# Attention of a hybrid block: scores and maxima ahead of the token projections, the first batch's weighted values by column quarters, the shift sums by additions

## The chip, the cores and the metric

The kernel runs on one core of one Trainium2 chip. Its time is device microseconds from the first to the last instruction of one execution on that core, as the median of several executions. TensorE multiplies (PE in the profile; PEld is its loading of weights), VectorE (DVE) works element by element and reduces, ScalarE (ACT) evaluates functions and copies, GpSimd (POOL) works element by element, SyncE (SP) issues DMAs. Each has a queue of its own in program order, and they wait for one another by semaphores only.

## What is computed

The block takes x of shape (16, 256, 128) through four layers, each on a layer norm of x and each added to x: attention with windows, a mixture of experts, a layer whose weights are trained in passing, and the mixture again. The change lies in the first layer:

```python
windows = [max(4, 128 // 2**h) for h in range(16)]
qk = x @ Wqk + bqk; q, k = split(qk); v = k           # 16 heads of 8 columns
mask = (j <= i) & (j > i - windows[h])
att = softmax(where(mask, q @ k.T / sqrt(8), -inf))
gates = softmax(x @ Wgate + bgate)                    # one per token and head
y = ((att @ v) * gates[..., None]).reshape(Bx, Tx, C) @ Wproj + bproj
x = x + y
```

Heads 0 to 4 have windows of 128, 64, 32, 16 and 8 tokens (the wide heads). Heads 5 to 15 see four tokens each (the narrow heads).

## The kernel before

The 16 batches go through in 8 pairs (numbered 0 to 7 here), one after the other, each pair through all four layers. A pair is 4 chunks: a chunk is 128 tokens of one batch where attention works, k = 0, 1 the first batch, k = 2, 3 the second. The order on each engine is the order in which the code is written for it, so the function `attention` stands five times, once for each engine. Loops over pairs are unrolled.

For the wide heads TensorE makes keys and queries of all tokens (L593, L594); DVE spreads the first batch's keys by head (L1233, semaphore `kw_ready`) and ACT the second's (L1001, `kw2_ready`). `scores(b)` adds the mask and the products in PSUM banks 0 to 3 (L585, L632). `maxima(b)` takes each row's maximum (L1240 to L1244); `lowered(b)` transposes the maxima (L645), writes the mask of the transposed scores (L585 on `bandT`) and, once `max_row(b)` has subtracted the maxima from the queries (L1250), makes the lowered scores transposed (L655, L660). ACT's `wide_probs(b)` takes their exponentials (L995) into `probT`. `weighted(b)` multiplies with the values: a block of 128x128 probabilities is the stationary side and the 9 columns of a head (8 values and a column of ones for the sum) are the moving side, 15 products for a batch, in banks 5 and 6. `wide_finish` divides and multiplies with the gates (L1300 to L1302).

For the narrow heads `by_token(k)` makes four shifted keys, the wide values, gate logits and queries of a chunk's tokens (L605, L607, `tok_ps`); ACT copies them to `token` (L990, `tok_ready`); POOL adds the bias of the queries and multiplies queries with the four keys (L1543, L1544, `qk_ready`); DVE sums over the 8 columns (`narrow_scores`, L1255). `gates` makes the gates and the wide values (L1264 writes `values`, `v_ready`; L1270 ends it, `gate_ready`). `narrow_maxima`, an exponential on ACT (L1011) and `narrow_weights` make the narrow weights; POOL multiplies them with the shifted values, one instruction for a batch (L1554, `weights_ready`), and DVE's `narrow_out(b)` sums the four shifts and the gated bias in one reduction over a strided axis (L1292).

At the end PE transposes the heads (`out_transposed`, L707), ACT copies them, PE multiplies with Wproj (L731), and DVE adds x + bproj, which POOL has put in `xb` at the head of its `attention` (L1538). In pairs 1 to 7 that POOL instruction waits until the DMA of the pair before has read `xb` (semaphore `x_out`), and what POOL does for the tokens stands behind it. `keep_clock(bank, times)` is a stand-in product of 512 columns with no use of its result (L540).

Of the kernel before, what the change touches and what calls it, by code (L numbers as in the profile page):

```python
# [8 lines left out]
P = 128  # L9
# [5 lines left out]
WIDE = 5  # L15
# [72 lines left out]
def hybrid_block(nc, t, out, layers="ABCD"):  # L88
# [45 lines left out]
    values = sb("values", [P, 4, WIDE, HD + 1])  # L134
# [32 lines left out]
    heads_outT = rg("A", PT)  # L167
    xb = rg("A", CHUNKS * CH)
# [285 lines left out]
    with nc.Block() as block:  # L454
        @block.gpsimd
        def _(pool):
            pool.memset(xpad[:, :, 0:NARROW - 1], 0.0)
            pool.memset(rowmax, 0.0)
            pool.memset(values, 1.0)
# [12 lines left out]
        sT_ps probT_ready pv_ps heads_ready outT_ps outT_ready proj_ps x_new  # L472
# [15 lines left out]
    for l, L in enumerate(layers):  # L488
# [7 lines left out]
        "weights_ready": 2, "narrow_out": 2, "s_ps": 2, "max_ready": 2, "maxT_ps": 2, "maxT_ready": 2, "sT_ps": 4, "probT_ready": 4, "pv_ps": 3,  # L496
# [23 lines left out]
    with nc.Block() as block:  # L520
# [15 lines left out]
        def _(pe):  # L536
# [51 lines left out]
            def attention():  # L588
# [84 lines left out]

                def weighted(b):

                    o = PS[:, 5:7, 0:WIDE * (HD + 1)].rearrange("p k (h d) -> p k h d", h=WIDE)
                    if b:
                        pe.wait_ge(S["heads_ready"], at("heads_ready", 1))

                    def old(h, k):  # L680
                        a = (512 + h * TOKENS if h < 4 else 3 * 512 + P) + k * P
                        return pe.matmul(o[:, k, h, :], probT[:, a:a + P], values[:, 2 * b, h, :], start=h == 0, stop=k == 0,  # L682
                                         skip_group_check=True)

                    def own(h):
                        a = h * P if h < 4 else 3 * 512
                        return pe.matmul(o[:, 1, h, :], probT[:, a:a + P], values[:, 2 * b + 1, h, :], start=False, stop=True,
                                         skip_group_check=True)
# [9 lines left out]
                    if b:  # L698
                        last.then_inc(S["pv_ps"], 1)
# [262 lines left out]
        def _(act):  # L962
# [21 lines left out]
            def attention():  # L984
# [13 lines left out]
                by_token(0)  # L998
# [5 lines left out]
                by_token(1)  # L1004
                by_token(2)
# [3 lines left out]
                act.activation(gn, gl, ACT.Exp).then_inc(S["gate_exp"], 1)  # L1009
                act.wait_ge(S["narrow_arg"], at("narrow_arg", 1))  # L1010
# [144 lines left out]
        def _(dve):  # L1155
# [74 lines left out]
            def attention():  # L1230
# [64 lines left out]
                def wide_finish(b, k, count):  # L1295

                    part = slice(2 * b + k.start, 2 * b + k.stop)
                    o = PS[:, 5 + k.start:5 + k.stop, 0:WIDE * (HD + 1)].rearrange("p k (h d) -> p k h d", h=WIDE)
                    dve.wait_ge(S["pv_ps"], at("pv_ps", count))
# [18 lines left out]
                narrow_out(0)  # L1318
                narrow_out(1)
                wide_finish(1, slice(0, 1), 2)  # L1320
                wide_finish(1, slice(1, 2), 3)
# [203 lines left out]
        def _(pool):  # L1525
# [7 lines left out]
            def attention():  # L1533

                pool.wait_ge(S["xn_ready"], at("xn_ready", CHUNKS))
                if turn[0]:
                    pool.wait_ge(x_out, 32 * turn[0])
                pool.tensor_tensor(xb4, x, bproj_rep.unsqueeze(1).to_broadcast([P, CHUNKS, CH]),  # L1538
                                   ALU.add).then_inc(S["xb_ready"], 1)

                for k in range(4):
# [4 lines left out]
                                       token[:, k, TOK - NC:TOK].unsqueeze(1).to_broadcast([P, NARROW, NC]), ALU.mult).then_inc(S["qk_ready"], 1)  # L1546
                pool.wait_ge(S["gate_ready"], at("gate_ready", 1))
# [92 lines left out]
```

## Time and profile before

| | us |
|---|---|
| median of 3 runs | 1550.1 (1546.16 to 1555.1) |
| the profiled execution | 1552.63 |
| its span, first to last instruction | 1550.8 |
| PE busy | 1427.9 (92% of the span) |
| DVE busy | 1103.3 (71%) |
| ACT, POOL busy | 681.1 (44%), 398.6 (26%) |
| mean granted clock of TensorE | 0.96 |

The span is eight times the same work behind some 64 us of loading. PE is the engine in the chain of waits for 80% of the span. A PE that is busy is not a PE at its peak: the granted clock is 1.00 (2.4 GHz) or 0.50 (1.2 GHz), and a stretch at 0.50 takes up to twice as long for the same rows. So the stage that the change touches is read twice, for who waits for whom, and for the clock that was granted in it.

### The profile page before, as it was taken

How to read it: one execution, taken by the hardware profiler on the slowest of the kernel's cores; microseconds unless marked ns; L12 is line 12 of the kernel's file. 1: busy time of each engine (PE TensorE's matmuls, PEld its weight loads, DVE VectorE, ACT ScalarE, POOL GpSimd, SP SyncE). 2: the span in 40 equal slices, each digit the busy share in tenths (PEclk: the TensorE clock that was granted, in tenths of full speed). 3: DMA queues.
4: the chain of work that ended last, by engine and by line, in shares of the span. 5: the costliest groups of instructions: out<-in, count | busy, mean ns of one | idle time of the engine just before them, and what ended most of it. 6: DMA issues, size and time to landing. Idle time of an engine off the chain costs nothing.

```text
span 1550.8 us, 27308 instructions
## 1 busy us (share of the span) xinstructions
PE 1427.9 (92%) x10597; PEld 1002.0 (65%) x10597; DVE 1103.3 (71%) x3058; ACT 681.1 (44%) x1263; POOL 398.6 (26%) x585
## 2 busy tenths in 40 slices
PE   3499989999899998999999998999989999899998
PEld 2276666666676666766667666676667666676665
DVE  3767876669656796568766787676876679656785
ACT  3234543345433653336543454434543355433652
POOL 2021421125120350204412143112422035020340
PEclk9699999899989999899998999989999999989999
DMA  6000000000000000000000000000000000000000
GB/s 207 7 1 1 2 8 8 1 1 1 8 8 1 1 1 8 8 1 1 2 15 1 1 2 8 8 1 1 2 8 8 0 1 2 8 8 1 1 2 7
DMA packets 21424, 13.96 MB, mean 9 GB/s; under 512 B 8080, under 2 KB 20160, under 8 KB 21296
## 3 DMA queue, kind: packets, MB, share of 16 engines
q1 hardware_dynamic: 17136, 7.30, 1.8%
q10 hardware_dynamic: 3664, 3.55, 0.7%
q8 instruction: 84, 1.38, 0.4%
q0 software_dynamic: 496, 1.37, 0.2%
q14 instruction: 44, 0.36, 0.1%
HBM read 10.11 MB, written 2.10 MB: 8 GB/s over the span
## 4 chain that ended last, share of the span: by engine, by line
PE 80%; DVE 8%; ACT 3%; issue 1%; DMA 1%; POOL 1%; SPq 0%; POOLq 0%
PE PS L763 10%; PE PS L578 9%; PE PS L842 7%; PE PS L580 7%; PE PS L579 6%; PE PS L837 6%; PE PS L893 4%; PE PS L540 3%; PE PS L872 3%; PE PS L682 2%; PE PS L882 2%; PE PS L754 2%; PE PS L821 2%; PE PS L585 2%; PE PS L660 1%
## 5 line engine op out<-in xcount | busy, mean ns | idle before, releaser
L763 PE MATMUL PS<-wdT,region 128*128 128x128 f32 x1152 | 163.7, 286 | 12.1 <-DVE region L1420 9.0
L763 PEld LDWEIGHTS PS<-wdT,region 128*128 128x128 f32 x1152 | 138.7, 191 | 48.7 <-DVE region L1420 20.6
L842 PEld LDWEIGHTS PS<-Wst,region 128*64 128x64 f32 x1792 | 95.5, 136 | 84.9 <-issue 42.5
L1027 ACT ACTIVATE region<-PS 128x512 f32<-128x512 f32 x144 | 86.1, 598 | 140.1 <-PE PS L580 139.9
L1420 DVE TENSOR_TENSOR region<-region,PS 128x512 f32<-128x512 f32 x128 | 87.9, 687 | 63.1 <-PE PS L754 63.1
L842 PE MATMUL PS<-Wst,region 128*64 128x128 f32 x1792 | 122.6, 279 | 0.0
L1063 ACT ACTIVATE region<-PS 128x512 f32<-128x512 f32 x128 | 76.4, 597 | 100.4 <-PE PS L842 100.3
L1412 DVE TENSOR_TENSOR region<-region,PS 128x512 f32<-128x512 f32 x144 | 97.9, 680 | 28.4 <-ACT region L1027 27.1
L1584 POOL TENSOR_TENSOR region<-region,s 128x512 f32<-128x512 f32 x64 | 66.7, 1043 | 196.8 <-DVE s L1487 196.8
L1449 DVE TENSOR_REDUCE var<-region 128x8 f32<-128x512 f32 x128 | 86.9, 679 | 42.0 <-ACT region L1063 42.0
L837 PE MATMUL PS<-Est,sum 128*128 128x512 f32 x224 | 115.1, 596 | 0.0
L1057 ACT ACTIVATE Wst<-PS 64x512 f32<-64x512 f32 x128 | 75.7, 591 | 45.7 <-PE PS L872 42.9
L1594 POOL TENSOR_TENSOR Est<-Est,region 128x512 f32<-128x512 f32 x64 | 82.0, 1281 | 40.3 <-DVE region L1500 40.3
L1047 ACT ACTIVATE region<-PS 128x512 f32<-128x512 f32 x128 | 75.5, 596 | 26.0 <-PE PS L580 19.8
L893 PE MATMUL PS<-wo,outT 128*128 128x128 f32 x512 | 73.2, 288 | 11.7 <-ACT outT L1047 11.7
L893 PEld LDWEIGHTS PS<-wo,outT 128*128 128x128 f32 x512 | 64.7, 198 | 18.5 <-ACT outT L1047 15.8
L540 PE MATMUL PS<-band,identb 128*128 128x512 bf16 x249 | 70.1, 423 | 6.4 <-PEq L454 6.4
L1574 POOL TENSOR_TENSOR x<-x,beo_rep 128x512 f32<-128x512 f32 x8 | 10.1, 1269 | 249.2 <-DVE xn L1187 249.2
L1538 POOL TENSOR_TENSOR region<-x,bproj_rep 128x512 f32<-128x512 f32 x8 | 10.1, 1262 | 236.0 <-DMA out<-region 229.8
L578 PE MATMUL PS<-xnT,wgT 128*128 128x512 f32 x144 | 66.2, 460 | 2.7
L1588 POOL TENSOR_TENSOR region<-region,ra 128x512 f32<-128x512 f32 x64 | 66.7, 1042 | 5.0
L1600 POOL TENSOR_TENSOR region<-x,xn 128x512 f32<-128x512 f32 x16 | 20.3, 1266 | 175.1 <-DVE xn L1187 175.1
(300 smaller groups left out, 3465.6 us busy)
## 6 DMA issues: line engine op xcount, KB each, us to landing
x<-L_attn_a_x SPq DMA_DIRECT2D x16, 128.0 KB, 2.8
out<-region SPq DMA_DIRECT2D x16, 128.0 KB, 2.5
region<-L_attn_b_wq ACTq DMA_DIRECT2D x1, 512.0 KB, 5.2
region<-L_ffn_Wg SPq DMA_DIRECT2D x1, 512.0 KB, 5.7
region<-L_ffn_Wu SPq DMA_DIRECT2D x1, 512.0 KB, 14.2
region<-L_attn_b_wk ACTq DMA_DIRECT2D x1, 512.0 KB, 7.4
region<-L_ffn_Wd SPq DMA_DIRECT2D x1, 512.0 KB, 19.3
region<-L_attn_b_wv ACTq DMA_DIRECT2D x1, 512.0 KB, 10.0
```

Of the source, the lines that this page charges most:

```text
L540: pe.matmul(PS[:, bank, :], identb, band[:, 0:512], start=True, stop=True)
L578: pe.matmul(o, lhs[:, 0], rhs[:, 0], start=start, stop=False)
L579: pe.matmul(o, lhs[:, 1], rhs[:, 0], start=False, stop=False)
L580: return pe.matmul(o, lhs[:, 0], rhs[:, 1], start=False, stop=True)
L763: last = pe.matmul(PS[:, 0, c * P:(c + 1) * P], hid[k][:, c * P:(c + 1) * P], wdT[:, order[k], :], start=(k == 0 and c == 0), stop=(k == B ...
L837: pe.matmul(o, sum64, Est[:, half(n)], start=True, stop=False, skip_group_check=True)
L842: last = pe.matmul(o[b * CHUNK:(b + 1) * CHUNK, h * P:(h + 1) * P], xT[:, hp, a:a + CHUNK], Wst[:, b, hp, :], start=False, stop=True, skip ...
L893: last = pe.matmul(o[:, 0:CH], outT[:, h, :], wo[:, h, :], start=(h == k and not first and n != LAST), stop=(h == k + 3 and n != LAST - 1))
L1027: act.activation(sg[k % 3], PS[:, 2 + k % 2, :], ACT.Silu).then_inc(S["sg_ready"], 1)
L1412: dve.tensor_tensor(hid[k], sg[k % 3], PS[:, 4 + k % 2, :], ALU.mult).then_inc(S["t_done"], 1)
L1420: dve.tensor_tensor(hid[k], hid[k], PS[:, 6 + k % 2, :], ALU.mult).then_inc(S["hid_ready"], 1)
L1449: dve.reduce_sum(col(dst, n), heads(src), AX.X).then_inc(S[ready], 1)
```

## The change

On PE, DVE and ACT the first batch's scores (and maxima) move ahead of the products by token. POOL's addition into `xb` moves from the head of its `attention` behind the four products of queries and keys. The first batch's weighted values get a function of their own: the values, padded to 32 columns, are the stationary side and 256 columns of probabilities move; the heads stand in column quarters of the array (PSUM partitions 0, 32, 64, 96, the fifth head in the first quarter again). The result lies transposed, so ACT copies it to a new tile `wideT` and PE transposes it back to bank 7 (`turned`), behind the second batch's `lowered`. Stand-in products are added at two places. On DVE the last narrow scores move ahead of the second maxima, `wide_finish(0)` behind `narrow_weights`, and `narrow_out` becomes three additions, each waiting for the one before.

```diff
-    values = sb("values", [P, 4, WIDE, HD + 1])
+    values = sb("values", [P, 4, WIDE, 32])
...
+                def weighted_by_rows(b):
+                    def parts(heads):
+                        o = [PS[h % 4 * 32:h % 4 * 32 + 32, 5, h // 4 * TOKENS:(h // 4 + 1) * TOKENS] for h in range(WIDE)]
+                        for h in heads:
+                            old = 512 + h * TOKENS if h < 4 else 3 * 512 + P
+                            pe.matmul(o[h], values[:, 2 * b, h, :], probT[:, old:old + TOKENS], start=h < 4, stop=False,
+                                      skip_group_check=True)
+                        for h in heads:
+                            own = h * P if h < 4 else 3 * 512
+                            last = pe.matmul(o[h][:, P:TOKENS], values[:, 2 * b + 1, h, :], probT[:, own:own + P], start=False, stop=True,
+                                             skip_group_check=True)
+                        return last
...
+                    parts((0, 1))
...
+                    parts((2, 3, 4)).then_inc(S["pv_ps"], 1)
+                def turned():
+                    pe.wait_ge(S["wideT_ready"], at("wideT_ready", 1))
+                    for k in range(2):
+                        a = k * WIDE * 32
+                        pe.transpose(PS[:, 7, a:a + P], wideT[:, k * P:(k + 1) * P], ident)
+                        last = pe.transpose(PS[:, 7, a + P:a + WIDE * 32], wideT[0:32, (2 + k) * P:(3 + k) * P], ident[0:32, 0:32])
+                    last.then_inc(S["turned"], 1)
...
-                by_token(0)
                 scores(0)
-                by_token(1)
-                by_token(2)
+                for k in range(3):
+                    by_token(k)
                 lowered(0)
                 by_token(3)
                 scores(1)
...
-                weighted(0)
+                weighted_by_rows(0)
+                keep_clock(4, 4)
                 lowered(1)
+                turned()
+                keep_clock(4, 2)
                 weighted(1)
+                pe.wait_ge(S["heads_ready"], at("heads_ready", 1))
...
+                act.wait_ge(S["pv_ps"], at("pv_ps", 1))
+                act.activation(wideT[:, 0:TOKENS], PS[:, 5, 0:TOKENS], ACT.Copy)
+                act.activation(wideT[0:32, TOKENS:PT], PS[0:32, 5, TOKENS:PT], ACT.Copy).then_inc(S["wideT_ready"], 1)
                 act.wait_ge(S["narrow_arg"], at("narrow_arg", 1))
...
-                    dve.reduce_sum(heads_out[:, 2 * b:2 * b + 2, WIDE * HD:CH],
-                                   weights[:, 2 * b:2 * b + 2, :].rearrange("p t (n w) -> p t w n", n=NARROW + 1), AX.X).then_inc(S["narrow_out"], 1)
+                    w = weights[:, 2 * b:2 * b + 2]
+                    link(dve.tensor_tensor(w[:, :, 0:2 * NC], w[:, :, 0:2 * NC], w[:, :, 2 * NC:4 * NC], ALU.add))
+                    link(dve.tensor_tensor(w[:, :, 0:NC], w[:, :, 0:NC], w[:, :, NC:2 * NC], ALU.add))
+                    dve.tensor_tensor(heads_out[:, 2 * b:2 * b + 2, WIDE * HD:CH], w[:, :, 0:NC], w[:, :, 4 * NC:5 * NC],
+                                      ALU.add).then_inc(S["narrow_out"], 1)
...
-                narrow_scores(0)
                 maxima(0)
                 max_row(0)
-                narrow_scores(1)
-                narrow_scores(2)
+                for k in range(3):
+                    narrow_scores(k)
                 gates()
+                scored = mark(narrow_scores(3))
                 maxima(1)
-                scored = mark(narrow_scores(3))
                 narrow_maxima(scored)
                 max_row(1)
-                wide_finish(0, slice(0, 2), 1)
                 narrow_weights()
+                wide_finish(0, slice(0, 2))
                 narrow_out(0)
...
-                pool.wait_ge(S["xn_ready"], at("xn_ready", CHUNKS))
-                if turn[0]:
-                    pool.wait_ge(x_out, 32 * turn[0])
-                pool.tensor_tensor(xb4, x, bproj_rep.unsqueeze(1).to_broadcast([P, CHUNKS, CH]),
-                                   ALU.add).then_inc(S["xb_ready"], 1)
                 for k in range(4):
...
+                pool.wait_ge(S["xn_ready"], at("xn_ready", CHUNKS))
+                if turn[0]:
+                    pool.wait_ge(x_out, 32 * turn[0])
+                pool.tensor_tensor(xb4, x, bproj_rep.unsqueeze(1).to_broadcast([P, CHUNKS, CH]),
+                                   ALU.add).then_inc(S["xb_ready"], 1)
```

How rows move is shown at three places. The first is PE at the head of the stage, before: the products by token of chunk 0 (L605, L607) stand ahead of the first batch's mask (L585) and scores (L632).

```order
L594 MATMUL PS<-xpad,wtwice 128x512
L605 MATMUL PS<-wtok,xpad 128x88 x3
L607 MATMUL PS<-wtok,xpad 128x232
L585 MATMUL PS<-band,identb 128x512 x3
...
L632 MATMUL PS<-region 128x512 [waits kw_ready,qw_ready]
...
L605 MATMUL PS<-wtok,xpad 128x88 [waits kw_ready]
```

The same place on PE in the changed kernel (L587 is the mask, L634 the scores, L607 and L609 the products by token):

```order
L596 MATMUL PS<-xpad,wtwice 128x512
L587 MATMUL PS<-band,identb 128x512 x3
...
L634 MATMUL PS<-region 128x512 [waits kw_ready,qw_ready]
...
L607 MATMUL PS<-wtok,xpad 128x88 x3
L609 MATMUL PS<-wtok,xpad 128x232
L607 MATMUL PS<-wtok,xpad 128x88 [waits kw_ready]
```

The mask and the scores now stand ahead of all three products by token that precede the first transposition of maxima. The second place is PE behind the second batch's scores, in the changed kernel, where before the 15 products of 9 columns of the first batch stood between v_ready and max_ready (L682, L686 are `weighted_by_rows`, L542 the stand-ins, L647 the maxima):

```order
L682 MATMUL PS<-region,values 32x256 [waits probT_ready,tok_ready,v_ready]
L682 MATMUL PS<-region,values 32x256
L686 MATMUL PS<-region,values 32x128 x2
L682 MATMUL PS<-region,values 32x256 [waits probT_ready]
L682 MATMUL PS<-region,values 32x256 x2
L686 MATMUL PS<-region,values 32x128 x3
L542 MATMUL PS<-band,identb 128x512 x4
L647 MATMUL PS<-ident,rowmax 64x128 [waits max_ready]
```

Ten products of 32 stationary columns and four stand-ins now lie ahead of the wait for the second maxima. The third place is POOL from the last of the four products of queries and keys (L1575, L1576) on, in the changed kernel:

```order
L1575 TENSOR_TENSOR region<-region,bq_rep 128x88 [waits tok_ready]
L1576 TENSOR_TENSOR region<-region 128x352 [waits pool_step]
L1582 TENSOR_TENSOR region<-x,bproj_rep 128x512 [waits xn_ready]
L1585 TENSOR_TENSOR region<-bk_rep,region 128x4x88 [waits gate_ready]
L1591 TENSOR_TENSOR region<-region 128x2x352 [waits narrow_ready]
```

The addition into `xb` (L1582) now runs directly behind the last of them, at the time at which DVE works on `gates`.

## Rows read from the trace of the kernel before

**Rows 1.** Windows, attention to next layer: us, busy (x) by engine, PEclk, DMA, GB/s

```profile
68.91:105.79 36.88, 34.85 (x245) 25.16 (x243) 23.62 (x62) 13.97 (x23) 9.95 (x12) 0.94 0.00 1
249.93:289.70 39.77, 37.36 (x246) 27.68 (x244) 24.12 (x63) 13.98 (x23) 11.16 (x13) 0.87 0.03 8
...
sum 320.01, PE 302.62 PEld 223.18 DVE 192.77 ACT 112.27 POOL 90.13; mean PE 37.83 PEld 27.90 DVE 24.10 ACT 14.03 POOL 11.27
```

**Rows 2.** Windows in the stage of pair 1, same columns

```profile
271.20:272.90 1.70, 1.70 (x12) 1.16 (x10) 1.60 (x7) 0.35 (x1) 0.00 (x0) 0.50 0.00 0
...
280.70:283.40 2.70, 2.44 (x9) 1.23 (x9) 0.56 (x3) 0.47 (x2) 0.00 (x0) 0.50 0.00 0
```

**Rows 3.** Timeline of PE, pair 1: start, us, line, xcount [idle before <-releaser]

```profile
251.72 0.80 PE L605 MATMUL PS<-wtok,xpad 128*128 128x88 f32 x6
...
252.78 0.97 PE L585 MATMUL PS<-band,identb 128*128 128x512 bf16 x5
253.69 1.99 PE L632 MATMUL PS<-region 64*128 64x512 f32 x10
...
259.74 0.66 PE L645 MATMUL PS<-ident,rowmax 128*64 128x128 f32 x8 [1.75 <-DVE rowmax L1244]
...
267.18 0.61 PE L682 MATMUL PS<-values,region 128*128 128x9 f32 x4
...
270.62 0.66 PE L645 MATMUL PS<-ident,rowmax 128*64 128x128 f32 x8
...
276.07 0.58 PE L682 MATMUL PS<-values,region 128*128 128x9 f32 x4 [0.36 <-ACT region L995]
...
280.73 0.67 PE L707 MATMUL PS<-ident,region 128*128 128x128 f32 x2
...
283.37 1.82 PE L731 MATMUL PS<-wproj,region 128*128 128x128 f32 x8 [0.26 <-ACT region L1015]
```

**Rows 4.** Timeline of DVE, pair 1, same columns

```profile
250.74 2.35 DVE L1233 TENSOR_SCALAR region<-PS,pick,pickb 128x256 f32<-128x256 f32 x5
256.84 0.52 DVE L1255 TENSOR_REDUCE region<-region 128x44 f32<-128x352 f32 x1 [3.76 <-POOL region L1544]
...
265.82 1.05 DVE L1264 TENSOR_TENSOR values<-region,bk_rep 128x160 f32<-128x160 f32 x1
...
267.39 0.68 DVE L1240 TENSOR_REDUCE rowmax<-PS 128x4 f32<-128x512 f32 x1
...
269.39 0.41 DVE L1244 TENSOR_REDUCE rowmax<-PS 128x1 f32<-128x256 f32 x1
...
271.03 0.34 DVE L1278 TENSOR_TENSOR region<-region 128x176 f32<-128x176 f32 x1
...
275.32 3.78 DVE L1292 TENSOR_REDUCE region<-region 128x176 f32<-128x880 f32 x2 [1.52 <-POOL region L1554]
```

**Rows 5.** Timeline of POOL, pair 1, same columns

```profile
254.21 1.27 POOL L1538 TENSOR_TENSOR region<-x,bproj_rep 128x512 f32<-128x512 f32 x1 [32.87 <-DMA out<-region]
...
265.70 0.99 POOL L1544 TENSOR_TENSOR region<-region 128x352 f32<-128x352 f32 x1
...
273.88 2.78 POOL L1554 TENSOR_TENSOR region<-region 128x704 f32<-128x704 f32 x2 [5.52 <-DVE region L1287]
```

**Rows 6.** Timeline of PE, third layer: products of 64 stationary columns and their neighbours

```profile
197.38 1.16 PE L893 MATMUL PS<-wo,outT 128*128 128x128 f32 x8
...
203.12 1.02 PE L837 MATMUL PS<-Est,sum 128*128 128x512 f32 x2
204.07 1.09 PE L842 MATMUL PS<-Wst,region 128*64 128x128 f32 x16
```

**Rows 7.** Timeline of PE, pair 0, second maxima to the second batch's weighted values

```profile
88.42 0.66 PE L645 MATMUL PS<-ident,rowmax 128*64 128x128 f32 x8
...
92.30 0.58 PE L682 MATMUL PS<-values,region 128*128 128x9 f32 x4 [0.36 <-ACT region L995]
```

**Rows 8.** Window at the end of the third layer, pair 4, columns as in rows 1

```profile
953.81:957.22 3.41, 3.41 (x17) 3.13 (x16) 0.69 (x1) 0.00 (x0) 0.00 (x0) 0.50 0.02 5
```

More of the change, by code:

```diff
@@ L167, in hybrid_block @@
     heads_outT = rg("A", PT)
+    wideT = rg("A", PT)
     xb = rg("A", CHUNKS * CH)
@@ L458, in _ @@
             pool.memset(rowmax, 0.0)
-            pool.memset(values, 1.0)
+            pool.memset(values[:, :, :, 0:HD + 1], 1.0)
+            pool.memset(values[:, :, :, HD + 1:32], 0.0)
         @block.sync
@@ L471, in hybrid_block @@
         qk_ready narrow_arg narrow_exp narrow_ready weights_ready narrow_out s_ps max_ready maxT_ps maxT_ready
-        sT_ps probT_ready pv_ps heads_ready outT_ps outT_ready proj_ps x_new
+        sT_ps probT_ready pv_ps wideT_ready turned heads_ready outT_ps outT_ready proj_ps x_new
         lg_ps lg_exp h_ps sg_ready t_done rep_ps hid_ready y_ps cw_ready cwT_ps cwT_ready
@@ L495, in hybrid_block @@
         "gate_arg": 1, "gate_exp": 1, "gate_ready": 1, "qk_ready": 4, "narrow_arg": 1, "narrow_exp": 1, "narrow_ready": 1,
-        "weights_ready": 2, "narrow_out": 2, "s_ps": 2, "max_ready": 2, "maxT_ps": 2, "maxT_ready": 2, "sT_ps": 4, "probT_ready": 4, "pv_ps": 3,
+        "weights_ready": 2, "narrow_out": 2, "s_ps": 2, "max_ready": 2, "maxT_ps": 2, "maxT_ready": 2, "sT_ps": 4, "probT_ready": 4, "pv_ps": 3, "wideT_ready": 1, "turned": 1,
         "heads_ready": 3, "outT_ps": 2, "outT_ready": 2, "proj_ps": 2, "x_new": 4,
@@ L686, in own @@
                         a = h * P if h < 4 else 3 * 512
-                        return pe.matmul(o[:, 1, h, :], probT[:, a:a + P], values[:, 2 * b + 1, h, :], start=False, stop=True,
+                        return pe.matmul(o[:, 1, h, :], probT[:, a:a + P], values[:, 2 * b + 1, h, 0:HD + 1], start=False, stop=True,
                                          skip_group_check=True)
@@ L697, in weighted @@
                         last = old(h, 0)
-                    if b:
-                        last.then_inc(S["pv_ps"], 1)
+                    last.then_inc(S["pv_ps"], 1)
                     for h in range(2, WIDE):
@@ L1291, in narrow_out, with wide_finish @@
                     dve.wait_ge(S["weights_ready"], at("weights_ready", b + 1))
-                    dve.reduce_sum(heads_out[:, 2 * b:2 * b + 2, WIDE * HD:CH],
-                                   weights[:, 2 * b:2 * b + 2, :].rearrange("p t (n w) -> p t w n", n=NARROW + 1), AX.X).then_inc(S["narrow_out"], 1)
-                def wide_finish(b, k, count):
-                    part = slice(2 * b + k.start, 2 * b + k.stop)
-                    o = PS[:, 5 + k.start:5 + k.stop, 0:WIDE * (HD + 1)].rearrange("p k (h d) -> p k h d", h=WIDE)
-                    dve.wait_ge(S["pv_ps"], at("pv_ps", count))
+                    w = weights[:, 2 * b:2 * b + 2]
[3 more added lines that the diff above has]
+                                      ALU.add).then_inc(S["narrow_out"], 1)
+                def wide_finish(b, k):
+                    part = slice(2 * b + k.start, 2 * b + k.stop)
+                    if b:
+                        o = PS[:, 5 + k.start:5 + k.stop, 0:WIDE * (HD + 1)].rearrange("p k (h d) -> p k h d", h=WIDE)
+                        dve.wait_ge(S["pv_ps"], at("pv_ps", 1 + k.stop))
+                    else:
+                        o = PS[:, 7, 0:2 * WIDE * 32].rearrange("p (k h d) -> p k h d", k=2, h=WIDE)
+                        dve.wait_ge(S["turned"], at("turned", 1))
                     link(dve.reciprocal(wden[:, part, :], o[:, :, :, HD]))
@@ L1304, in wide_finish @@
                                       ALU.mult).then_inc(S["heads_ready"], 1)
-                narrow_scores(0)
                 maxima(0)
                 max_row(0)
-                narrow_scores(1)
-                narrow_scores(2)
+                for k in range(3):
+                    narrow_scores(k)
                 gates()
+                scored = mark(narrow_scores(3))
                 maxima(1)
-                scored = mark(narrow_scores(3))
                 narrow_maxima(scored)
                 max_row(1)
-                wide_finish(0, slice(0, 2), 1)
                 narrow_weights()
+                wide_finish(0, slice(0, 2))
                 narrow_out(0)
                 narrow_out(1)
-                wide_finish(1, slice(0, 1), 2)
-                wide_finish(1, slice(1, 2), 3)
+                wide_finish(1, slice(0, 1))
+                wide_finish(1, slice(1, 2))
                 for k in range(2):
```

10 lines of the change are left out of this document (4 added, 6 removed).

## The prediction

> **What bounds the kernel now.** I read the windows of the attention stage first [rows 1]: from the first product of keys to the first of the next layer the eight stages take 320.01 us, pair 0 36.88 and pair 1 39.77, so pairs 1 to 7 take 320.01 - 36.88 = 283.13, a mean of 40.4. This is a fifth of the span; nothing outside it is edited. Then the timeline of PE in pair 1 [rows 3]: PE is busy nearly throughout, it sits idle for 1.75 us ahead of the first transposition of maxima (259.74), and elsewhere hardly. The idle time is a chain: POOL begins with the addition into xb, which waits for the DMA of the pair before until 254.21 and lasts 1.27 [rows 5]; so the first product of queries and keys is late, DVE sits idle for 3.76 us until the narrow scores at 256.84 [rows 4], and the maxima stand behind those on DVE. Third, the granted clock [rows 2]: 0.50 in 271.20 to 272.90, behind the first batch's products of 9 columns, and again in 280.70 to 283.40, behind the second's. So three things cost here: the start, the half clock in the second `lowered`, and the half clock at the end.
>
> I go through pair 1 and keep its clock times. All sums start at the profiled 1552.63 us (span 1550.8), which lies 2.5 us above the median of the runs, 1550.1; the forecast is scaled down by that at the end.
>
> **Start.** The mask may begin when the queries' product is out (251.72) instead of 252.78 [rows 3], but the scores wait for kw_ready: DVE's L1233 ends at 250.74 + 2.35 = 253.09 [rows 4]. So the scores begin at 253.2 instead of 253.69, and end at about 255.1 (their 1.99 includes the drain). DVE's maxima take 267.39 to 269.80, 2.4 us [rows 4], so they are ready at 257.6. Meanwhile PE makes three products by token at 252.78 - 251.72 = 1.06 each [rows 3], until 258.35. The transposition then begins at 258.35 instead of 259.74: 1.4 us gained, and PE is the bound. From there to the end of the second scores (267.18 - 259.74 = 7.44) nothing changes: 265.8.
>
> **First weighted values.** Before: 267.18 to 270.62, 3.44 us. After: five products of 256 and five of 128 columns; each product in float32 is two instructions, 3840 columns in all. L837 moves 1024 columns in 1.02 us, 1.0 ns each; L842 with half the stationary columns 2048 in 1.09, 0.53 ns each, so two column halves work nearly side by side [rows 6]. Four quarters one after the other would take 3.8 us, all side by side a quarter, 1.0; the first quarter carries two heads, 1536 columns, and takes 1.5. I take 1.5, as L842 is the nearest row. With four stand-ins (each 512 columns in bf16; five mask instructions take 0.97, so at most 0.8 together) PE is done at 268.1.
>
> **What then ends last** is DVE. Before, the second maxima followed L1264 and three short instructions; now the last narrow scores (L1255, 0.52) come ahead of them, and POOL's xb (1.27) comes beside `gates`. L1264 adds 160 elements in 1.05 us, while L1278 adds 176 in 0.34 [rows 4]. L1264 begins 0.12 behind POOL's L1544, which ends at 266.69, and ends 0.18 behind it, at 266.87 [rows 4, 5]. I read that as waiting: an addition of two SBUF tiles on DVE stands still while POOL reads its own. The other reading, that its 8-wide pieces are slow, would leave 0.18 to chance. The Trainium skill, SBUF — State Buffer, section Who interferes with whom, says that a VectorE instruction with two SBUF inputs and a GpSimd instruction that reads SBUF hold a shared port in turn, each for its whole length, and that a reduction never contends. The trace agrees with the 1.05 against 0.34. By that rule two steps of this change work against it; without it the sum would be that of rival 1.
>
> So: POOL's last product ends at 266.69 - 1.4 = 265.3, L1264 at 265.5, xb runs from 265.5 to 266.8, and L1270 (two SBUF inputs, the end of `gates`) waits until then: 266.95 instead of 266.1. Narrow scores to 267.4, maxima to 269.8. The second `lowered` begins at 269.9 instead of 270.62. Of the 1.4 us 0.7 are left, and the shorter first weighted values hide in this wait: up to 3.8 us for them would cost only 0.5.
>
> **Second lowered.** Before 276.07 - 270.62 = 5.45, most of it at half clock; in pair 0, at full clock, 92.30 - 88.42 = 3.88 [rows 7], 0.36 of it a wait for ACT that is now filled. The turned transposes and two stand-ins add about 0.9. With the clock up: 3.88 - 0.36 + 0.9 = 4.4, so the second weighted values begin at 274.3 (before 276.07). I take the full clock here: the 3.44 us of 9-column products ahead of the fall at 271.2 [rows 2, 3] are gone, and so is the idle 1.75; 1.7 us of waiting for maxima with the stand-ins ahead of it takes their place. ACT's two copies into wideT lie between 267.3 and the narrow exponential at 271, on an idle engine: nothing.
>
> **Second weighted values**: 3.44 at full clock, to 277.75.
>
> **The narrow chain.** The narrow argument is ready 271.37 - 269.80 - 0.52 = 1.05 behind the maxima (L1278 against L1244, less L1255), at 270.9. From there POOL's L1554 began 273.88 - 271.37 = 2.5 later [rows 4, 5]; with `wide_finish(0)` out of the way I take 2.0, so 272.9, and with 2.78 it ends at 275.7. `narrow_out` was 1.9 for a batch (L1292, 3.78 for two). An addition of 352 elements should take about 0.5, one of 176 takes 0.34: 0.52 + 0.34 + 0.34 with their waits is 1.25. But the first one waits for POOL's second multiplication and ends some 0.35 behind it, 276.05; the first batch is out at 276.8, the second at 278.05. The strided reductions, which by L1292's two equal halves did not wait for POOL, would have been out at 277.8 or so: the additions bring nothing here. The transposes L707 begin at 278.15 instead of 280.73: 2.6 us.
>
> **Tail.** L707 to the end of L731 took 283.37 + 1.82 - 280.73 = 4.46, at half clock [rows 2, 3]. I keep that: the second batch still has 3.4 us of 9-column products just ahead. Behind it the layer norm follows DVE and moves as a whole.
>
> **Sum.** Pair 1 falls from 39.77 to 37.2. I take 37.2 for pairs 1 to 7, where the second `lowered` and weighted values no longer differ by clock: 283.13 - 260.4 = 22.7 saved. Pair 0 waits for no DMA and ran its middle at full clock; it has nothing to gain at the start, DVE's 0.8 more ahead of the second maxima and up to 0.9 in the second lowered, against the narrow sums that ended later there: a loss of 0.3. 1552.63 - 22.4 = 1530.2; scaled by 1550.1/1552.63: **1528**.
>
> **Rivals.**
> 1. *DVE and POOL don't hold each other up.* L1270 is not delayed (0.8 less), the narrow sums end 0.8 sooner, and L707 waits only for the products: 1.25 a pair, 8 x 1.25 = 10, **1518**. For it: L1264's 8-wide pieces; against it: its end 0.18 behind POOL's.
> 2. *The clock stays up to the projection.* L893 does eight such products in 1.16 against L731's 1.82 [rows 6, 3]; at that ratio the tail of 4.46 is 2.85: 8 x 1.6 = 13, **1515**. Against it: nothing is put between the second weighted values and L707.
> 3. *The first fall stays*: the quarters and 1.7 us of waiting stand where the 9-column products stood. Lowered at 5.45 instead of 3.9, 8 x 1.55 = 12, **1540**.
> 4. *The array empties at each change of shape.* The Trainium skill, TensorEngine Tiling (Array Packing), section Key Properties, says that a change of tiling mode drains TensorE. There are six more changes here, into and out of the quarters and around the two 32-row transposes. Four small instructions of L682 take 0.61 with their drain [rows 3], so one emptying costs less than that; at 0.25 each it is 1.5 a pair, 12 in all, **1540** or a little above. Against it: L842 begins at 204.07 while L837 ends at 204.14 [rows 6].
> 5. *Slower.* The clock falls behind the quarters and stays low through the second lowered (3.5 to 7.0), the turning and stand-ins (0.9 to 1.8) and the second products (3.44 to 6.9): 7.8 a pair at most, 8 x 7.8 = 62, **1590**, and half of that 1559. It decides where the clock takes more than 22.4/8 = 2.8 us a pair. For it: the wait of 1.7 us stands directly behind the quarters and their stand-ins. Against it: before, 3.4 us of them with no stand-in brought one fall, and the clock rose during `lowered` each time.
>
> Something else moves with the stage: the clock also falls at the end of the third layer in some pairs, as at 953.81 in pair 4, 3.41 us at 0.50 [rows 8], which costs up to 1.7; a few more or fewer are 5 us on either side.
>
> **How the numbers follow.** Forecast 0.42, rival 1 0.15, rival 2 0.12, rival 3 0.17, rival 4 0.05, rival 5 0.05, and 0.04 that the gains end in later waits and nothing is left. A measurement of this kernel tells about 0.5% (7.8 us) from no change, so faster means below 1542. The forecast and rivals 1 and 2 lie below with all that surrounds them; of rivals 3 and 4 a third ends within 0.5%. Faster 0.84, same 0.11, slower 0.05. The range takes in rivals 1 to 4: 1509 to 1544.
>
> **What would show it.** Right: the transposition of maxima 8.4 us behind the first product in pairs 1 to 7, no idle DVE ahead of the first maxima; L1302 (the old L1270) and the first addition each stretched until POOL ends; `lowered(1)` at 1.00; L707's successor about 28.2 us into the stage; 0.50 in the tail. Wrong, if the additions run in 0.5 beside POOL, if PE waits less than 1 us for the second maxima, or if the window of the second `lowered` shows 0.50.

## The result and the profile after

The changed kernel takes 1540.29 us (median of 19 runs, 1534.32 to 1547.01) against 1554.62 for the kernel before (19 runs on the same chips), a ratio of 0.9915, 95% interval 0.9898 to 0.9932. The time lies in the forecast's range, but the change is 14.3 us, where the forecast had 22.4. The profiled execution took 1537.48 us, its span is 1535.7 (before 1550.8).

The windows of the stage come first, bounded and with columns as in [rows 1]:

```profile
70.50:107.60 37.10, 34.41 (x240) 23.50 (x243) 23.60 (x66) 14.62 (x25) 11.21 (x13) 0.95 0.00 1
251.77:290.12 38.35, 35.36 (x241) 24.29 (x243) 24.22 (x67) 14.62 (x25) 12.25 (x14) 0.91 0.03 8
435.48:472.52 37.04, 34.22 (x242) 23.52 (x244) 24.18 (x67) 14.62 (x25) 11.20 (x13) 0.95 0.04 8
...
sum 301.67, PE 278.72 PEld 191.31 DVE 193.07 ACT 116.93 POOL 93.67; mean PE 34.84 PEld 23.91 DVE 24.13 ACT 14.62 POOL 11.71
```

The stage gives 320.01 - 301.67 = 18.3 us. It comes in two lengths: 37.04 to 37.16 in pairs 2, 3 and 5, and 38.16 to 38.38 in pairs 1, 4, 6 and 7, with a granted clock of 0.95 and 0.91. The forecast had 37.2 for all seven. Of the 18.3 us, 9.6 lie in pairs 2 and 7 alone, which took 42.48 and 42.30 before, where the clock had also fallen in the first `lowered`. This is pair 2 of the kernel before:

```profile
433.85:476.33 42.48, 40.50 (x245) 29.97 (x243) 24.23 (x63) 14.20 (x23) 11.91 (x14) 0.80 0.03 7
```

The windows inside the stage of pair 1 (second `lowered`, second weighted values, then two halves of the tail) show where the clock differs; the last two rows answer to [rows 2]:

```profile
271.52:276.28 4.76, 4.60 (x44) 3.59 (x45) 2.97 (x10) 2.18 (x3) 1.76 (x2) 1.00 0.01 3
276.28:279.80 3.52, 3.41 (x31) 3.32 (x29) 3.35 (x8) 0.00 (x0) 1.01 (x1) 1.00 0.00 0
279.80:283.20 3.40, 2.83 (x9) 1.63 (x10) 1.10 (x7) 0.88 (x3) 0.00 (x0) 0.50 0.00 0
283.20:286.60 3.40, 3.18 (x12) 2.09 (x13) 2.14 (x11) 1.40 (x3) 0.00 (x0) 0.50 0.01 2
```

The second `lowered`, which had 1.7 us at 0.50, is now at 1.00. The half clock of the tail is as long as before, 6.8 us, and begins as far into the stage (28.0 us, before 28.1), but the work under it is another. Before, it was over when the stand-ins behind the projection began (windows, then PE, pair 1 of the kernel before):

```profile
283.40:285.00 1.60, 1.60 (x8) 1.60 (x9) 0.37 (x1) 1.47 (x2) 0.00 (x0) 0.56 0.00 0
285.00:287.80 2.80, 2.80 (x15) 1.18 (x14) 2.30 (x13) 0.93 (x2) 0.00 (x0) 1.00 0.00 0
...
285.03 2.97 PE L540 MATMUL PS<-band,identb 128*128 128x512 bf16 x13
287.84 0.30 PE L563 MATMUL PS<-ident,xn 128*128 128x128 f32 x1
```

Now it reaches past the projection and into them.

The timeline of PE in pair 1, columns as in [rows 3]:

```profile
260.37 0.66 PE L647 MATMUL PS<-ident,rowmax 128*64 128x128 f32 x8
...
267.80 0.65 PE L682 MATMUL PS<-region,values 128*32 128x256 f32 x8
...
269.22 1.04 PE L542 MATMUL PS<-band,identb 128*128 128x512 bf16 x4
271.52 0.66 PE L647 MATMUL PS<-ident,rowmax 128*64 128x128 f32 x8 [1.26 <-DVE rowmax L1276]
...
274.97 0.33 PE L700 MATMUL PS<-ident,region 128*128 128x128 f32 x1
275.23 0.24 PE L701 MATMUL PS<-ident,region 32*128 32x32 f32 x1
...
276.28 0.51 PE L710 MATMUL PS<-values,region 128*128 128x9 f32 x4
...
280.11 0.66 PE L734 MATMUL PS<-ident,region 128*128 128x128 f32 x2 [0.42 <-DVE region L1327]
...
282.74 2.07 PE L761 MATMUL PS<-wproj,region 128*128 128x128 f32 x8 [0.26 <-ACT region L1047]
284.60 1.49 PE L542 MATMUL PS<-band,identb 128*128 128x512 bf16 x3
286.31 2.26 PE L542 MATMUL PS<-band,identb 128*128 128x512 bf16 x9 [0.22 <-issue]
288.40 0.27 PE L565 MATMUL PS<-ident,xn 128*128 128x128 f32 x1
288.51 0.27 PE L567 MATMUL PS<-ident,xn 128*128 128x128 f32 x1
```

The idle 1.75 ahead of the first maxima's transposition is gone. The quarters take 269.22 - 267.80 = 1.42 where 3.44 stood, and their four stand-ins (269.22) are followed by a wait of 1.26 for the second maxima. At the end, the stand-ins ahead of the next layer norm's transposes (L542) take from 284.60 to 288.40, 3.8 us. They took 2.8 before (285.03 to 287.84), and they still take 2.8 in pair 2 of this kernel, whose half clock lasts only 3.4 us and is over by then:

```profile
466.19 1.77 PE L761 MATMUL PS<-wproj,region 128*128 128x128 f32 x8 [0.26 <-ACT region L1047]
467.80 2.97 PE L542 MATMUL PS<-band,identb 128*128 128x512 bf16 x12
470.63 0.33 PE L565 MATMUL PS<-ident,xn 128*128 128x128 f32 x1
```

DVE's timeline in pair 1 has the two stretched instructions and the additions, as [rows 4]:

```profile
267.88 0.83 DVE L1302 TENSOR_TENSOR region<-region 128x64 f32<-128x64 f32 x1
...
276.19 1.12 DVE L1340 TENSOR_TENSOR region<-region 128x10 f32<-128x10 f32 x1
...
277.51 0.52 DVE L1325 TENSOR_TENSOR region<-region 128x352 f32<-128x352 f32 x1
...
279.62 0.34 DVE L1327 TENSOR_TENSOR region<-region 128x176 f32<-128x176 f32 x1
...
286.78 1.12 DVE L1219 TENSOR_SCALAR xn<-x,mv,rstd 128x128 f32<-128x128 f32 x4
289.47 0.69 DVE L1259 CAST xnT<-PS 128x512 fp32r<-128x512 f32 x1 [1.58 <-PE PS L567]
```

and POOL's, as [rows 5]:

```profile
267.28 1.35 POOL L1582 TENSOR_TENSOR region<-x,bproj_rep 128x512 f32<-128x512 f32 x1
...
274.51 2.78 POOL L1591 TENSOR_TENSOR region<-region 128x704 f32<-128x704 f32 x2 [4.93 <-DVE region L1319]
```

L1302, 64 elements a partition, stands until POOL's L1582 has ended at 268.63. L1340, only 10 elements, stands until L1591 has ended at 277.29. It is the small product of `wide_finish(0)`, just ahead of the additions, which then run undisturbed. And DVE waits 1.58 us for the layer norm's transposes, where it waited 0.53 before.

### The profile page after: what moved, and what is told of

The parts are those of the page before. It is cut to its first block, busy times and chain, and to the rows that moved or that the text cites. A ratio compares the mean times of both kernels' runs of the same rounds, so it can differ in the third digit from the quotient of the medians.

```text
span 1535.7 us, 27317 instructions
## 1 busy us (share of the span) xinstructions
PE 1403.9 (91%) x10557; PEld 970.7 (63%) x10597; DVE 1103.4 (72%) x3090; ACT 685.7 (45%) x1279; POOL 399.4 (26%) x586
## 4 chain that ended last, share of the span: by engine, by line
PE 78%; DVE 12%; ACT 3%; issue 1%; DMA 0%; SPq 0%
PE PS L793 10%; PE PS L580 9%; PE PS L872 7%; PE PS L582 7%; PE PS L581 7%; PE PS L867 6%; PE PS L923 4%; PE PS L542 3%; PE PS L902 3%; PE PS L912 2%; PE PS L784 2%; PE PS L851 2%; PE PS L607 2%; PE PS L859 1%; PE PS L662 1%
## 5 line engine op out<-in xcount | busy, mean ns | idle before, releaser
L1450 DVE TENSOR_TENSOR region<-region,PS 128x512 f32<-128x512 f32 x144 | 97.9, 680 | 28.2 <-ACT region L1059 27.0
L542 PE MATMUL PS<-band,identb 128*128 128x512 bf16 x272 | 79.8, 422 | 9.9 <-PEq L455 7.0
L1575 POOL TENSOR_TENSOR region<-region,bq_rep 128x88 f32<-128x88 f32 x32 | 12.1, 378 | 287.0 <-ACT region L1020 287.0
## 6 DMA issues: line engine op xcount, KB each, us to landing
region<-L_ffn_Wu SPq DMA_DIRECT2D x1, 512.0 KB, 15.1
```

The costliest lines, as they stand in the source:

```text
L542: pe.matmul(PS[:, bank, :], identb, band[:, 0:512], start=True, stop=True)
L1450: dve.tensor_tensor(hid[k], sg[k % 3], PS[:, 4 + k % 2, :], ALU.mult).then_inc(S["t_done"], 1)
```

## The experiments

Five runs take the change apart (additions alone, additions undone, quarters undone, the four stand-ins out, the start undone). Two test the wait of DVE for POOL, two the tail, and one puts together what helped. All ratios are to the kernel before on the same chip. Each sum of the eight stages is bounded as above. It comes from one profiled execution, and the clock moves it: pair 0 alone took 36.88 us in the kernel before and 40.64 in e6, which starts the stage in the same order.

**The additions alone**, in the kernel before (e6_adds_alone):

```diff
-                    dve.reduce_sum(heads_out[:, 2 * b:2 * b + 2, WIDE * HD:CH], ...
+                    link(dve.tensor_tensor(w[:, :, 0:2 * NC], w[:, :, 0:2 * NC], w[:, :, 2 * NC:4 * NC], ALU.add))
+                    ...
```

> The kernel before with the three additions in narrow_out alone, all else as before. Theory (what the additions are worth is set by what is late at that place): the first addition of the first batch waits for POOL's second multiplication, 1.3 us or more instead of 0.52, the narrow sums end within 0.3 us of before, and in pairs 1 to 7 TensorE's products at half clock end later anyway: same as before within 2 us, 1554. Rival (the additions bring the gain of the whole change, as the reductions put back took it away): 1542 to 1545.

1552.72 us, ratio 1.0 (0.9982 to 1.0018): nothing. Its profile has the span of the kernel before (1550.9), though its stages sum to 317.0 and not 320.01. Its DVE timeline in pair 1 shows what the forecast had said of the first addition:

```profile
281.12 1.72 DVE L1293 TENSOR_TENSOR region<-region 128x352 f32<-128x352 f32 x1 [1.52 <-POOL region L1557]
...
283.50 0.52 DVE L1293 TENSOR_TENSOR region<-region 128x352 f32<-128x352 f32 x1
```

The first takes 1.72, the same addition for the second batch 0.52; POOL's L1557 ran until 282.44. The sums are ready at 284.8, but PE's 9-column products, at half clock, keep L707 until 286.47, so that saves nothing.

**The additions undone**, in the changed kernel (e3_reduced), the same diff backwards:

> The changed kernel with narrow_out as one strided reduction for a batch again. Theory as predicted (the additions bring nothing, since the first of them would wait for POOL): 1540, the same within 2 us. Rival from the trace of the changed kernel (it is wide_finish's small product, L1340, that waits until POOL has ended, and the additions then run undisturbed): the narrow sums end 1.4 us later, the transposes behind them too, 8 x 1.4 = 11 us, 1551.

1553.03 us, ratio 0.9995 (0.9976 to 1.0014): the whole gain is gone. The stages sum to 313.43, 11.8 more than with additions; 3.4 of them lie in pair 0, whose clock differs too. DVE's timeline in pair 1 tells why:

```profile
281.32 1.12 DVE L1337 TENSOR_TENSOR region<-region 128x10 f32<-128x10 f32 x1
...
282.63 3.76 DVE L1324 TENSOR_REDUCE region<-region 128x176 f32<-128x880 f32 x2
```

The small product has waited for POOL's end (282.41), so both reductions start behind that, and L734 follows at 286.54 after an idle 1.73 on PE, 29.7 us into the stage against 28.3 with additions.

**The first batch's 9-column products again**, rest of the change kept (e4_columns):

```diff
-                weighted_by_rows(0)
-                keep_clock(4, 4)
+                weighted(0)
                 lowered(1)
-                turned()
-                keep_clock(4, 2)
                 weighted(1)
```

ACT's two copies go too, and `wide_finish(0)` stands ahead of `narrow_weights`, as before.

> The changed kernel with the first batch's weighted values by 15 products of 9 columns again, without quarters, copies, turning and stand-ins, and its wide_finish ahead of narrow_weights; the new order of scores, maxima, POOL and the additions stay. The 3.44 us of products end at about 19.5 us into the stage, before the second maxima (19.75), so at full clock they cost nothing and 0.9 us of turning and stand-ins is saved. Theory (the quarters' worth is the clock): 0.50 is granted in the second lowered again, the stage takes 38.5 to 39.5 instead of 37.7, 1546 to 1552. Rival (the new order alone makes the gain): no fall there, 1533 to 1540.

1552.47 us, ratio 0.9988 (0.9971 to 1.0005). The stages sum to 313.49, and the half clock is back in the second `lowered` of pair 1 (window):

```profile
273.90:280.70 6.80, 6.80 (x43) 5.89 (x45) 4.60 (x15) 0.35 (x1) 0.95 (x1) 0.50 0.00 0
```

Additions and quarters each bring nothing without the other (the new start is in both runs). The transposes L734 wait for DVE's sums and for PE's products. One part shortens the one chain, the other part the other.

**Quarters or stand-ins?** The four stand-ins behind the quarters left out (e9_no_four):

```diff
                 weighted_by_rows(0)
-                keep_clock(4, 4)
```

> The changed kernel without the four stand-in products behind the first batch's quarters; the two behind the turning stay. Which of the two keeps the clock at 1.00 in the second lowered, the shorter quarters or the stand-ins? Theory A, the quarters: without the stand-ins TensorE waits up to 2 us instead of 1.26 for the second maxima, lowered(1) is at 1.00 all the same, stages of 37.0 to 38.4, median 1538 to 1543. Theory B, the stand-ins: half clock appears in the second lowered in pairs 1 to 7, 1.5 us in each, stages about 39, median about 1550.

1541.72 us, ratio 0.9934 (0.9908 to 0.9959), the stages sum to 305.63. Both theories hold, in different pairs:

```profile
253.21:292.82 39.61, 36.23 (x237) 26.14 (x239) 23.34 (x67) 14.72 (x25) 11.23 (x13) 0.87 0.03 8
436.97:473.90 36.93, 33.12 (x237) 23.36 (x239) 24.20 (x67) 14.62 (x25) 11.22 (x13) 0.95 0.03 8
...
799.24:838.82 39.58, 36.19 (x238) 25.98 (x240) 23.36 (x67) 14.72 (x25) 11.37 (x14) 0.87 0.03 7
```

The rows are pairs 1, 2 and 4. In pairs 1, 4, 5 and 6 the second `lowered` has the half clock, in pairs 2, 3 and 7 not. So the quarters alone keep the clock in three of seven pairs, and with the stand-ins it stays in all seven. It costs less in the median than theory B gave, and with 6 runs against the changed kernel's 19 no difference is established.

**The start undone**: chunk 0's products by token and narrow scores ahead of the first scores, and POOL's xb at its head, as before (e10_old_start):

```diff
+                by_token(0)
                 scores(0)
-                for k in range(3):
-                    by_token(k)
+                by_token(1)
+                by_token(2)
```

> The changed kernel with the order of before at the head of the stage on every engine: products by token of chunk 0 and their narrow scores ahead of the first scores, POOL's addition into xb at its head. Quarters, turning, stand-ins, additions stay. Theory: the idle 1.75 us ahead of the first transposition of maxima comes back in pairs 1 to 7 (1.4 us), and L1302 stands alone again (0.22 instead of 0.83, 0.6 less); net 0.8 in 7 pairs, 5 to 6 us, median about 1546. Rival 1: the wait brings the half clock back into the second lowered, 1.5 us more a pair, median about 1555. Rival 2: the start was hidden behind DVE anyway, and giving up the collision makes up for it: 1538 to 1542.

1549.76 us, ratio 0.9966 (0.9952 to 0.998); the stages sum to 313.63. PE's timeline in pair 1 has the idle time back and what follows it:

```profile
265.38 0.66 PE L647 MATMUL PS<-ident,rowmax 128*64 128x128 f32 x8 [1.75 <-DVE rowmax L1278]
265.97 1.78 PE L587 MATMUL PS<-bandT,identb 128*128 128x128 bf16 x10
```

Ten masks take 1.78 here and 1.00 in the changed kernel. The wait brings the half clock, though in the *first* `lowered` (0.51 from 265.97 to 269.40), in pairs 1 to 3; their stages are 39.2 to 40.4, the others 38.7 to 38.8. Neither theory nor rivals had that place. The new start is worth 1549.76 - 1540.29 = 9.5 us, where the theory had 5 to 6, and that although this run also gives L1302 its 0.6 us back; of the 12.0 us by which the stages are longer, 7.3 lie in pairs 1 to 3.

**POOL's xb out of DVE's way** (e1_xb_late): it stands behind the product that waits for `gate_ready`, so behind L1302.

```diff
-                pool.tensor_tensor(xb4, x, bproj_rep...
                 pool.wait_ge(S["gate_ready"], at("gate_ready", 1))
                 pool.tensor_tensor(weights[:, :, KEYS:KEYS + NC]...
+                pool.tensor_tensor(xb4, x, bproj_rep...
                 pool.wait_ge(S["narrow_ready"], at("narrow_ready", 1))
```

> The changed kernel with POOL's addition into xb moved once more, behind the product of bias and gates that waits for gate_ready. Theory (an addition of two SBUF tiles on DVE waits while POOL reads SBUF): the last step of gates (L1302) falls from 0.83 us to 0.22, the second maxima and the second transposition of maxima come 0.6 us earlier, the stage gets 0.6 shorter in each of the 8 pairs: 5 us, 1535. Rival (the 0.83 is the instruction's own): L1302 stays at 0.83, nothing moves, 1540.

1534.12 us, ratio 0.9871 (0.9844 to 0.9897), stages 295.51. In DVE's timeline of pair 1 L1302 is back at 0.22:

```profile
270.07 0.22 DVE L1302 TENSOR_TENSOR region<-region 128x64 f32<-128x64 f32 x1
```

So the collision cost 0.6 directly. In all it is 6.2 / 8 = 0.8 us a stage, but a part of that is the clock: the long half clock of the tail stands in three pairs here (1, 2 and 7) and in four of the changed kernel. Among pairs of like clock the stage is 0.5 us (long) and 0.7 us (short) shorter on average.

**One operand of the small product in PSUM** (e5_psum_recip): the first batch's reciprocals stay in bank 7, so that the product reads SBUF once.

```diff
-                    link(dve.reciprocal(wden[:, part, :], o[:, :, :, HD]))
-                    link(dve.tensor_tensor(wden[:, part, :], wden[:, part, :], gn[:, part, 0:WIDE], ALU.mult))
+                    link(dve.reciprocal(den, o[:, :, :, HD]))
+                    link(dve.tensor_tensor(wden[:, part, :], den, gn[:, part, 0:WIDE], ALU.mult))
```

> The changed kernel with the first batch's reciprocals of wide_finish left in PSUM, so that the small product behind them (L1340 there) has one SBUF input instead of two. Theory (two SBUF inputs wait for POOL, one does not): that product falls from 1.12 us to 0.2, and now the first addition of narrow_out begins while POOL still multiplies and is the one that is stretched, from 0.52 to about 1.0; the narrow sums end 0.3 to 0.4 us earlier, 8 x 0.3 = 2 us, 1538. Rival (it waits for something else, such as TensorE's transposes): it stays at 1.12 and nothing moves, 1540.

1537.44 us, ratio 0.9917 (0.9893 to 0.994). The wait moves on to the first addition, as DVE's timeline shows; POOL's two products ran from 277.39 to 280.16:

```profile
279.07 0.17 DVE L1344 TENSOR_TENSOR region<-PS,region 128x10 f32<-128x10 f32 x1
...
279.44 1.11 DVE L1325 TENSOR_TENSOR region<-region 128x352 f32<-128x352 f32 x1
```

The mechanism is shown: 0.17 instead of 1.12 beside the same POOL work, and the next instruction with two operands in SBUF takes the wait over. Only what the small instructions take themselves is won: the sums end 2.33 us behind POOL (282.49 against 280.16), in the changed kernel 2.67 (279.96 against 277.29). The stages sum to 300.18, 1.5 less; the ratio does not tell this run from the changed kernel (0.9915).

**Fewer stand-ins ahead of the layer norm's transposes** (e2_ln_six):

```diff
-                    keep_clock(4, (8 if l == AFTER_C else 13) if l else 6)
+                    keep_clock(4, (8 if l == AFTER_C else 6 if l == 1 else 13) if l else 6)
```

> The changed kernel with 6 instead of 13 stand-in products ahead of the second layer's transposes. Theory (where the clock stays at 0.50 through the projection, the 13 stand-ins last longer than DVE's layer norm and delay it): the stage of pairs 1, 4, 6 and 7 falls from 38.4 to 37.2 us, that of the others stays at 37.1: 4 to 5 us, 1535.5. Rival (the stand-ins are needed there): the clock falls to 0.50 in the router or the first products of the mixture, and the time rises to 1545 or more.

1534.23 us, ratio 0.9883 (0.9856 to 0.991); the stages sum to 298.69 and are 37.13 to 37.52 in every pair. PE's timeline in pair 1:

```profile
285.58 2.53 PE L542 MATMUL PS<-band,identb 128*128 128x512 bf16 x6
288.16 0.33 PE L565 MATMUL PS<-ident,xn 128*128 128x128 f32 x1
```

With the same 6.8 us at half clock the transposes start 35.4 us into the stage instead of 288.40 - 251.77 = 36.6. Pairs 1, 4, 6 and 7 fall from 153.2 to 149.1 us in sum. The whole gain, 6 us by the medians, is not this edit's for certain: the stages hold 3.0 of it, the profile also has two stretches at half clock at the end of the third layer instead of four, and the intervals of the two ratios overlap a little (the changed kernel's begins at 0.9898).

**Stand-ins between the second batch's heads** (e7_tail), to keep the clock up:

```diff
+                        keep_clock(4, 1)
...
+                        if h + 1 < WIDE:
+                            keep_clock(4, 1)
```

> The changed kernel with one stand-in product behind each of the first four heads of the second batch's weighted values. Theory (the fall of the clock ahead of the projection is what the tail costs): four stand-ins take 0.9 us, the transposes begin 0.6 later at full clock, and where 1.00 is then granted to the end of the projection, the rest is 1.6 us shorter and the layer norm's stand-ins no longer delay it: the stage falls from 37.7 to 36.3 where it holds, 1528 to 1536. Rival (the clock falls all the same): 0.6 a pair is lost, 1545.

1541.55 us, ratio 0.9943 (0.9923 to 0.9963). The clock falls 28.1 us into the stage of pair 1, as in the changed kernel (28.0), and for as long (window):

```profile
281.50:288.33 6.83, 6.57 (x24) 4.11 (x24) 3.17 (x17) 2.24 (x4) 0.00 (x0) 0.50 0.00 1
```

So the clock was not kept up. The stages sum to 302.7, 1.0 more, and the ratio does not tell this run from the changed kernel. What would keep the clock up in the tail stays open.

**What helped, together** (e8_best): xb late, the reciprocals in PSUM and six stand-ins.

> Three edits on the changed kernel together: POOL's addition into xb behind the product of bias and gates, 6 stand-ins ahead of the second layer's transposes, and the first batch's reciprocals left in PSUM. If they act at different places (theory), the gains add: 6 + 6 + 2 us, 1526 to 1530. If they hide behind one another, 1533 to 1535, no better than the first alone.

1525.58 us (4 runs, 1524.65 to 1527.22), ratio 0.9835 (0.9816 to 0.9855): it beats both kernels. By the ratios, xb alone is worth 0.44% against the changed kernel, six stand-ins 0.32% and the reciprocals nothing; together they bring 0.80%, so they do not hide behind one another. The stages are 35.5 to 36.2 in pairs 1 to 7:

```profile
253.82:289.55 35.73, 33.17 (x239) 23.05 (x237) 23.21 (x67) 14.62 (x25) 11.12 (x13) 0.95 0.04 8
...
sum 289.08, PE 267.77 PEld 185.31 DVE 185.19 ACT 116.93 POOL 89.00; mean PE 33.47 PEld 23.16 DVE 23.15 ACT 14.62 POOL 11.13
```

## Why the forecast was right in part, and where it failed

**The times up to the tail** came within 0.3 us. Counted from the first product of keys in pair 1: maxima transposed at 8.6 (forecast 8.4), quarters 1.42 (1.5), second `lowered` at 271.52 - 251.77 = 19.75 (20.0), second weighted values at 24.5 (24.4), L734 at 28.3 (28.2). In part two misses cancel: the second `lowered` began a little early, and with the turning it took 4.76 instead of 4.4. The clock was 1.00 in the second `lowered`, 0.50 in the tail. L1302 waits for POOL's xb, for 0.83 - 0.22 = 0.6 us (forecast 0.8), and e1 shows that moving xb gives it back.

**The step that failed** is the last: "Behind it the layer norm follows DVE and moves as a whole." It does not where the half clock goes on. The work moved forward, the half clock did not: in pair 1 it begins 28.0 us into the stage (before 28.1) and lasts 6.8 us in both kernels. The projection now begins 30.97 us into the stage (before 33.44), so the 13 stand-ins behind it come while TensorE is still at 0.50 in pairs 1, 4, 6 and 7. They take 3.8 us instead of 2.8, the projection's products 2.07 instead of 1.77 in pair 2, and together this is the 1.3 between the stages of pairs 1 and 2. Stand-ins that had lain beside DVE's work became the path. The four stages are 153.2 in sum against 4 x 37.2 = 148.8: 4.4 us. e2 takes them off the path, the four stages fall to 149.1, and the difference between pairs is gone. What sets the half clock to 3.4 us in one pair and 6.8 in another stays open. The price stood in the trace of before: in its pairs 2 and 7 the tail's half clock began only 0.7 to 0.9 us ahead of the transposes L707 (2.7 in pair 1), lay over the same stand-ins, and they took 3.6 us (pair 7):

```profile
1395.92 3.77 PE L540 MATMUL PS<-band,identb 128*128 128x512 bf16 x13
1399.54 0.27 PE L563 MATMUL PS<-ident,xn 128*128 128x128 f32 x1
```

**Right time by luck, wrong account: the narrow sums.** "The additions bring nothing here" is wrong: without them e3 loses 11.8 us in the stages, 12.7 by the medians. The forecast let the first addition wait for POOL and a reduction not, so both would have ended at the same time. But `wide_finish(0)`, which it took as out of the way, has a two-operand product of its own that meets POOL first (L1340). Behind it neither kind of sum overlaps POOL any more, and 2.45 us of additions (277.51 to 279.96) stand against 3.76 of reductions. The first addition, which was to be stretched until POOL ends, took 0.52 behind POOL's end. The sum still came out as forecast, since the wait ended with POOL either way. The two-SBUF-operand reading itself holds. The Trainium skill, SBUF — State Buffer, section Who interferes with whom, says that VectorE and GpSimd then hold their shared port in turn and that reductions are exempt. The runs agree: 10 elements took 1.12 and, with one operand in PSUM, 0.17 (e5); and two reductions take 3.78 beside POOL [rows 4] and 3.76 without (e3).

**The rest of the difference.** The profiled spans differ by 15.1, not by the stage's 18.3. Pair 0 starts at 70.50 instead of 68.91: 1.6. Whether that is chance is not shown: the start was 69.54 in e6, which loads as the kernel before does, and 70.50 to 71.80 in the ten profiles of the changed kernel and the runs built on it. Another 1.6 lies between the stages, where the clock falls at the end of the third layer in four pairs instead of three, once for 6.83 us. The forecast allowed 5 us on either side for that. So of 22.4 forecast 4.1 are missing in the stage, 3.2 outside it, and 0.8 is between profile and medians. The forecast in us also rested on a median of three runs, 1550.1; 19 runs give 1554.6.

**The rivals.** Rivals 3 and 4 named 1540, the time that came, but neither's mechanism made it. 1 (no hold-up between DVE and POOL) fell with L1302 and L1340, 2 (clock up to the projection) with 0.50 in the tail, 3 (the first fall stays) with 1.00 in the second `lowered`; e4, which has it, is (313.49 - 301.67) / 8 = 1.48 longer a stage, close to the 1.55 of that rival, though it leaves out the turning and stand-ins too. 4 (emptying at each change of shape) is not settled. At the way into the quarters nothing is seen: from the scores to the next products it is 1.92 us in both kernels (265.88 to 267.80, before 265.26 to 267.18). Around the 32-row transposes the starts lie 0.26 and 0.17 apart (274.97, 275.23, 275.40), where those of two 128-row transposes lie 0.11 apart (288.40, 288.51), so up to 0.15 a change may be there, less than the 0.25 of that rival. That one starts before the row ahead of it ends, as the forecast argued, shows little, since the ends of matmuls are modelled in the profile. 5 did not come. That its wait behind the quarters matters is shown by e9: without the stand-ins the clock falls there in four of seven pairs.

## What to carry to other kernels

Where two chains end at one wait, the parts of a change have no prices of their own: additions alone brought 0.0%, quarters and start without additions 0.05%, additions and start without quarters 0.12%, all three 0.85%; so shorten both before judging either. Ahead of a tile-sized GpSimd instruction look at which VectorE instruction with two SBUF operands comes next, however small, and move one of the two or leave one operand in PSUM. And when work ahead of stand-in products moves earlier, count them again at the half clock, for then they may end last.

## What the runs showed of the hardware

A VectorE product of 10 elements a partition waited 0.95 us for GpSimd, until the GpSimd instruction that ran when it began had ended (1.12 in the changed kernel, 0.17 in e5). GpSimd lost little: xb took 1.35 beside L1302, and 1.27 behind it (e1).

The granted clock of the same instructions differs from pair to pair. This is a window of the changed kernel at the end of the third layer of pair 6, whose instructions are those of every pair; pairs 0, 2, 3 and 5 have no such stretch:

```profile
1310.60:1317.43 6.83, 5.92 (x24) 4.63 (x25) 1.15 (x6) 1.13 (x3) 0.00 (x0) 0.50 0.01 2
```

The profiles had from two (e2 and e9) to eight (e5) stretches at half clock at that place, and a pair with a short one takes 1.2 to 1.7 us more between its stages. What decides it there is not settled by these runs.
